# A two-branch attention kernel: linear branch with the projection folded into its key-value product, and an earlier split of the first row maxima

## Chip, cores and metric

The kernel runs on the 8 cores of one Trainium2 chip. Each core works on its own two images of the batch of 16, with no exchange between cores. The metric is the device time in microseconds (us) of the slowest core; lower is better.

## What is computed

Two layers follow each other. The first is softmax attention over the 1024 pixels of an image (128 channels, 8 heads of 16), with a residual. The second is a linear attention with two sides: the plain projections ("raw", r in the code) and the projections after a 5x5 depthwise and a grouped 1x1 convolution ("aggregated", a in the code). Cut to what matters:

```python
# first layer, per image, xs = pixels x channels
w = softmax(einsum('bshd,bthd->bsth', q, k) * SCALE, axis=2)
x = einsum('bsth,bthd->bshd', w, v) @ W_out + b_out + xs
# second layer
qkv = conv1x1(x, w_qkv)                                      # raw side
agg = conv1x1(depthwise5x5(qkv, w_dw), w_pw, groups=48)      # aggregated side
q, k, v = relu(..[:8]), relu(..[8:16]), pad(..[16:], ones)   # 16 heads of 8 on each side
out = einsum('bhde,bhen->bhdn', einsum('bhdn,bhen->bhde', v, k), q)
out = out[:, :, :-1] / (out[:, :, -1:] + EPS)                # divide by the padded row
return x + conv1x1(concat(raw, agg), w_proj)
```

## The kernel before

The order of everything is written out by hand in a text table, SCHEDULE. Each engine walks the same table and does its own share of every step, in order; semaphores join them. A step's place in the table therefore sets its place in each engine's queue. The table has three parts.

**Front.** Input loads, the first query and key products, and the row maxima of group 0. Softmax needs a shift by the row's maximum of the scores, so there are 256 `mx` steps: TensorE makes a 128 x 512 block of scores (L1146 for group 0, L1154 for the others) and VectorE reduces it (L1462). The 11 groups of queries are (image, half of the heads, columns). When a group's last maximum is taken, one more reduction makes `mx_col` (L1466), the unit `mxT` turns it into rows on TensorE (L982, in f32 with `ident`), and VectorE splits the negated rows into three bf16 parts with four operations (L1361 to L1368). The step `mx_rows` then has SP, the DMA-issuing engine, write the three parts with one DMA each (L852) into three extra rows of `q_stack`. A group's `scores` wait for that. SP's next steps, the stacked keys and queries of the second head half (`load_stack`, L779 and L782, six DMAs each), stand behind it in SP's queue.

**Slots 0 to 63.** Each slot holds two `scores` steps (TensorE, L1177), ScalarE's exponentials of them (L1278), and later a `weigh` (probabilities times values, L1193). Between them stand all other units: maxima of later groups, output projections, `qkv` of the second layer, convolution, and the raw side of image 0. In the slots all units share one PSUM bank, `misc`.

**Behind all attention** (the tail): the last image's convolution and both sides' linear attention, over eight banks in turn, and the stores.

The convolution has 25 taps for each channel tile and row piece, named (image, piece, tile). Some pieces have 20 taps on TensorE (L1041). The others are steps `dve` (one multiply-add on VectorE, L1491) and `pool` (a product on ScalarE, L1332, and an addition on GpSimd, L930). All taps of a piece and tile add into the same accumulator `dw`, so they run one after another. Pieces have 448 and 576 columns for image 0 and 448, 256 and 320 for image 1.

The linear branch, for side s in r, a and image b: units `svk` (key-value product by head, masked, L1414), `sden` and its reciprocal (L1077, L1420, L1422), `snum` (key-value product times queries, 128 x 512 for each half i, L1086, copied out of PSUM by ScalarE, L1247 and L1255), `l_wide` (the reciprocals spread over columns by ScalarE, L1312), `sdiv` (four transposes of it, L1091, and a VectorE product with the numerators, L1427), and `proj`: the product of `w_proj` with the raw side (L1104, may come early as `raw_half`) plus that with the aggregated side (L1098), added to x by VectorE (L1430) and stored (L858).

## Time and profile before

| | us |
|---|---|
| median of 3 runs | 340.47 (339.36 to 350.7) |
| the profiled execution's own time | 340.55 |
| its span (slowest core; the eight cores have 336.2 to 338.8) | 338.8 |
| VectorE busy | 289.1 (85%) |
| ScalarE busy | 239.6 (71%) |
| GpSimd busy | 160.4 (47%) |
| TensorE clock granted | full in all 40 slices |

The span runs from the first to the last instruction; 1.75 us of the execution's time lie around it. TensorE shows 323.0 us busy (95%), but its matmuls are pipelined and their ends are modelled, so that this is no measure of its work; the interval at which equal matmuls follow each other in the chain is. Times below are from the start of the span. The tail begins at about 275.7 us, behind the last `weigh`.

### The profile page before, as it was taken

The page shows a single profiled execution, that of the slowest core. Times are in us where ns is not written, and L with a number is a line of the kernel's source. Part 1 is how long each engine was busy: PE and PEld are TensorE (multiplying, and loading weights), DVE is VectorE, ACT ScalarE, POOL GpSimd, SP SyncE. Part 2 cuts the span into 40 slices and gives each one's busy share as a digit, 9 for nine tenths or more (in the row PEclk, how much of TensorE's full clock was granted, in tenths as well). Part 3 has the DMA queues.
Part 4 walks back from the last instruction along what each step waited for, and adds up shares of the span by engine and source line. Part 5 has one row for each costly group of instructions (what it writes and reads, how often), then busy time and mean ns, then how long its engine had stood idle before and what let it go on. Part 6 is the DMA issues. An engine that isn't in the chain of part 4 may idle for free.

```text
span 338.8 us, 6677 instructions; the slowest of 8 cores (336.2 to 338.8 us)
## 1 busy us (share of the span) xinstructions
PE 323.0 (95%) x2381; PEld 154.8 (46%) x2381; DVE 289.1 (85%) x516; ACT 239.6 (71%) x369; POOL 160.4 (47%) x146
## 2 busy tenths in 40 slices
PE   7878899999999999999999999998999999999996
PEld 2233534432333333333355443453556566667583
DVE  2678899999987989998898979899986789999954
ACT  1443756475867589997997989696998866657651
POOL 3633347600005013654768396956117658847810
PEclk9999999999999999999999999999999999999999
DMA  5477438000016610010330033000640032000001
GB/s 141 90 100 104 57 60 117 21 0 0 5 8 117 72 49 3 1 49 0 88 72 1 4 78 80 0 3 1 153 96 4 3 87 54 2 0 3 33 32 62
DMA packets 16615, 15.66 MB, mean 46 GB/s; under 512 B 6590, under 2 KB 13126, under 8 KB 16582
## 3 DMA queue, kind: packets, MB, share of 16 engines
q1 hardware_dynamic: 15960, 15.14, 22.6%
q8 instruction: 19, 0.31, 0.5%
q10 hardware_dynamic: 622, 0.10, 0.3%
q14 instruction: 14, 0.11, 0.1%
HBM read 1.76 MB, written 1.05 MB: 8 GB/s over the span
## 4 chain that ended last, share of the span: by engine, by line
PE 61%; DVE 25%; issue 4%; DMA 3%; SPq 3%; POOL 3%; ACT 1%; ACTq 0%; DVEq 0%; POOLq 0%
PE o_ps L1193 15%; PE st L1177 12%; DVE mx_half L1462 11%; PE mxs L1154 10%; DVE dw L1491 7%; PE misc L1041 6%; PE misc L1009 3%; POOL dw L930 3%; DMA bq<-in_L_conv_b_proj 2%; PE misc L1154 1%; PE misc L1003 1%; DMA q_stack<-dw 1%; SPq L782 1%; SPq L779 1%; PE mxs L1146 1%
## 5 line engine op out<-in xcount | busy, mean ns | idle before, releaser
L930 POOL TENSOR_TENSOR dw<-dw,dw_product 128x448 f32<-128x448 f32 (+3 forms) x102 | 121.4, 1203 | 95.7 <-ACT dw_product L1332 82.7
L1462 DVE TENSOR_REDUCE mx_half<-mxs 128x1 f32<-128x512 f32 x216 | 140.1, 680 | 20.2 <-PE mxs L1154 12.6
L1278 ACT ACTIVATE probs<-st 128x1024 f32<-128x1024 f32 x86 | 85.7, 1025 | 28.4 <-PE st L1177 27.3
L1154 PE MATMUL mxs<-k_stack,q_stack 96*128 96x512 bf16 x209 | 75.4, 383 | 5.1 <-DVE mx_half L1462 2.2
L1491 DVE SCALAR_TENSOR_TENSOR dw<-padded,w_dw_sb,dw 128x448 f32<-128x448 f32 (+3 forms) x98 | 76.2, 810 | 3.2 <-POOL dw L930 2.8
L1177 PE MATMUL st<-q_stack,k_stack 99*128 99x256 bf16 (+1 forms) x352 | 73.7, 321 | 0.3 <-ACT probs L1278 0.3
L1332 ACT ACTIVATE dw_product<-padded,w_dw_sb 128x448 f32<-128x448 f32 (+3 forms) x102 | 64.5, 662 | 5.1 <-POOL dw L930 4.8
L1154 PEld LDWEIGHTS mxs<-k_stack,q_stack 96*128 96x128 bf16 x209 | 19.4, 97 | 63.0 <-DVE mx_half L1462 44.2
L1193 PE MATMUL o_ps<-probs,v_sb 128*32 128x256 f32 (+1 forms) x480 | 45.8, 479 | 0.0
L1177 PEld LDWEIGHTS st<-q_stack,k_stack 99*128 99x128 bf16 x352 | 33.0, 98 | 25.7 <-issue 6.8
L1278 ACT ACTIVATE l_raw<-st 128x1024 f32<-128x1024 f32 x21 | 21.5, 1024 | 7.0 <-PE st L1177 6.2
L894 POOL TENSOR_TENSOR dw_product<-dw_product,dw 128x512 f32<-128x512 f32 x8 | 9.2, 1155 | 28.5 <-ACT dw_product L1213 28.5
L1041 PE MATMUL misc<-k_stack,conv_w 128*32 128x288 f32 (+2 forms) x360 | 22.2, 390 | 0.4 <-ACT q_raw L1225 0.3
L1278 ACT ACTIVATE q_agg<-st 128x1024 f32<-128x1024 f32 x21 | 21.6, 1026 | 0.8 <-PE st L1177 0.7
L918 POOL TENSOR_TENSOR conv_w<-own_channel,w_stack 128x1920 f32<-128x1920 f32 x1 | 3.4, 3422 | 37.4 <-DMA w_stack<-w_dw_sb 37.4
L1193 PEld LDWEIGHTS o_ps<-probs,v_sb 128*32 128x32 f32 x480 | 11.7, 108 | 16.9 <-issue 11.2
L1462 DVE TENSOR_REDUCE mx_half<-misc 128x1 f32<-128x512 f32 x27 | 18.4, 682 | 0.9 <-PE misc L1154 0.7
L1193 PE MATMUL o_ps<-l_raw,v_sb 128*32 128x256 f32 (+1 forms) x112 | 19.2, 496 | 0.0
L1193 PE MATMUL o_ps<-q_agg,v_sb 128*32 128x256 f32 (+1 forms) x112 | 19.0, 492 | 0.0
L1041 PEld LDWEIGHTS misc<-k_stack,conv_w 128*32 128x32 f32 x360 | 11.0, 108 | 10.8 <-issue 2.5
L1009 PE MATMUL misc<-x_all,w_qkv_t 128*128 128x512 f32 (+1 forms) x24 | 11.6, 562 | 0.4 <-DVE x_all L1405 0.4
L1154 PE MATMUL misc<-k_stack,q_stack 96*128 96x512 bf16 x27 | 10.3, 381 | 0.0
(241 smaller groups left out, 388.6 us busy)
## 6 DMA issues: line engine op xcount, KB each, us to landing
k_stack<-dw SPq DMA_DIRECT2D x24, 128.0 KB, 4.7
q_stack<-dw SPq DMA_DIRECT2D x48, 64.0 KB, 3.3
k_stack<-padded SPq DMA_DIRECT2D x32, 81.0 KB, 2.1
k_stack<-padded SPq DMA_DIRECT2D x16, 126.0 KB, 2.3
k_stack<-padded SPq DMA_DIRECT2D x16, 72.0 KB, 2.1
x_all<-in_x SPq DMA_DIRECT2D x4, 256.0 KB, 5.5
out<-x_all SPq DMA_DIRECT2D x3, 256.0 KB, 2.0
q_stack<-mx_part SPq DMA_DIRECT2D x18, 2.0 KB
```

Of the source, the lines that this page charges most:

```text
L894: pool.tensor_tensor(left, left, parts[b][:, PARTS * t, half(i)], ALU.subtract).then_inc(rest_ready, 1)
L918: pool.tensor_tensor(conv_w[:, :, :], own_channel[:, :].unsqueeze(1).broadcast_to(shape), w.unsqueeze(2).broadcast_to(shape), ALU.mult).th ...
L930: pool.tensor_tensor(acc, acc, dw_product[:, adds % PRODUCTS, 0:n], ALU.add).then_inc(pool_adds, 1)
L1009: return pe.matmul(to[:, 0:CHUNKS[b][n][1]], w_qkv_t[:, t, :], y[:, chunk(b, n)], start=True, stop=True)
L1041: ins = pe.matmul(grid(to[32 * j:32 * j + 32, 0:rows * SIDE]), conv_w[:, (j * CT + t) * TAPS + dx, :], image[:, r * rows:r * rows + rows, ...
L1154: pe.matmul(banks[COUNT.bank[step]], q_stack[0:STACK, hf, h, queried], k_stack[0:STACK, b, h, half(kh)], start=True, stop=True).then_inc(m ...
L1177: ins = pe.matmul(to, k_stack[0:STACK + PARTS, b, quad * QUAD + h, tile(kt)], q_stack[:, hf, quad * QUAD + h, at], start=True, stop=True)
L1193: ins = pe.matmul(o_ps[32 * h:32 * h + 32, 0:width(g)], v_sb[:, b, kt, c0:c0 + 32], moving, start=(kt == 0), stop=(kt == KT - 1))
L1278: act.activation(probs_of(s, i), st[:, heads, :], ACT.Exp, scale=SCALE).then_inc(probs_ready, 1)
L1332: act.activation(grid(to), taps_of(b, c, t, tap), ACT.Copy, scale=w_dw_sb[:, t, tap:tap + 1]).then_inc(product_ready, 1)
L1462: dve.tensor_reduce(mx_half[:, g % 2, at, kh:kh + 1], banks[COUNT.bank[step]], AX.X, ALU.max).then_inc(mx_taken, 1)
L1491: ins = dve.scalar_tensor_tensor(out=acc, in0=taps_of(b, c, t, tap), scalar=w, in1=acc, op0=ALU.mult, op1=ALU.add)
```

## The change

Three things change.

1. **Linear branch.** `num` is gone, with its ScalarE copy. The division is applied to the queries: `div` multiplies the spread reciprocals with `q_act` directly. The key-value product goes into the projection weights: `turn` transposes the masked 128 x 128 product (TensorE) and VectorE copies it into `vk_turned` (the buffer of `two_ones`); `fold` multiplies it with that side's `w_proj` (128 columns) and VectorE copies the result into `folded` (the buffer of `w_in_sb`). `proj` and its raw half use the folded weights. So 8 matmuls of 128 x 512 and 8 ScalarE copies go; 4 transposes, 4 matmuls of 128 columns and 8 VectorE copies of 128 x 128 come.
2. **First maxima.** For group 0 alone, the three bf16 parts are made from the 128 x 8 column, ahead of the turn; the turn is two bf16 matmuls giving 12 rows; one VectorE copy makes `first_rows`, and one DMA writes all three rows.
3. **The table is reordered.** Among other moves, `dve` taps go from 50 to 59 in the slots and from 51 to 47 in the tail, `pool` taps from 73 to 68 in the slots and stay 33 in the tail. In the slots the added `dve` taps are 7 of 448 columns (1.0) and 2 of 576 (0.1); the four that leave the tail are 2 of 448 (1.0), 1 of 320 (1.2) and 1 of 576 (0.1). The tail's `pool` taps change by -1 of 448 (1.0), -1 of 256 (1.1), +1 of 320 (1.2) and +1 of 576 (0.1). Three `warm` matmuls of the front go.

Four lines of the new table:

```diff
 # Slot 41.
-scores mx pool.0.0.1 osum.1.0 mx scores load_conv.1 mx mxT.1.2 l_wide.0.0
+scores*2 rturn.0.0 mx*2 osum.1.0 l_wide.0.0 mx
 # Slot 42.
-scores mx weigh mx rnum.0.1 mx scores mx pool.0.0.0 pool.0.0.1 mx rdiv.0.0 mx pool.0.1.0
+scores rfold.0.0 mx pool.0.1.0 mxT.1.2 mx weigh mx scores
```

The code:

```diff
+        vk_turned = two_ones[:, :]
+        folded = w_in_sb[:, :].rearrange("p (n c) -> p n c", c=C)
+
+        def folded_of(name, b):
+
+            return folded[:, b if name[0] == "r" else BATCH, :]
...
-                    sp.wait_ge(mx_parts_ready, g + 1)
+                    if g == 0:
+                        wait_unit_free(sp, "mxT", 0, 0)
+                        sp.dma_start(q_stack[STACK:STACK + PARTS, hf, quad * QUAD:quad * QUAD + QUAD, at],
+                                     first_rows[:, :]).then_inc(mx_rows_loaded[0], 16)
+                        continue
+                    sp.wait_ge(mx_parts_ready, g)
...
+                        pe.wait_ge(unit_b_ready, 1)
+                        pe.wait_ge(first_parts_ready, 1)
+                        rows = PARTS * QUAD
+                        for n in range(FIRST // 128):
+                            ins = pe.matmul(to[0:rows, tile(n)], first_parts[:, n * rows:n * rows + rows], unit_b[:, :],
+                                            start=True, stop=True)
+                        return ins
...
-                if name[1:] == "num":
+                if name[1:] == "turn":
+
                     wait_unit_free(pe, name[0] + "vk", b, 0)
-                    if side:
-                        wait_unit_free(pe, "aq", b, i)
-                    else:
-                        wait_unit_free(pe, "qkv", b, chunk_of(b, half(i).stop - 1))
-                    return pe.matmul(to, vk[side][:, :], q_act[side][:, half(i)], start=True, stop=True)
+                    return pe.transpose(to[:, 0:128], vk[side][:, :], ident[:, :])
+                if name[1:] == "fold":
+
+                    wait_unit_free(pe, name[0] + "turn", b, 0)
+                    wait_unit_free(pe, "w_proj", 0, 0)
+                    return pe.matmul(to[:, 0:C], vk_turned, w_proj_t[:, side, :], start=True, stop=True)
...
+                wait_unit_free(pe, "afold", b, 0)
                 wait_unit_free(pe, "adiv", b, min(i, 1))
                 at = proj_columns(b, i)
-                return pe.matmul(to[:, 0:at.stop - at.start], w_proj_t[:, 1, :], l_agg[:, at], start=False, stop=True)
+                return pe.matmul(to[:, 0:at.stop - at.start], folded_of("afold", b), l_agg[:, at], start=False, stop=True)
 
             def raw_product(b, i, to):
 
+                wait_unit_free(pe, "rfold", b, 0)
                 wait_unit_free(pe, "rdiv", b, min(i, 1))
                 at = proj_columns(b, i)
-                pe.matmul(to[:, 0:at.stop - at.start], w_proj_t[:, 0, :], l_raw[:, b, at], start=True, stop=False)
+                pe.matmul(to[:, 0:at.stop - at.start], folded_of("rfold", b), l_raw[:, b, at], start=True, stop=False)
...
                     if t == 0:
+                        if b:
+                            for at in range(HALVES):
+                                wait_unit_free(act, "rdiv", b - 1, at)
                         ins = act.activation(q_act[0][:, chunk(b, n)], src[:, 0:size], ACT.Relu)
...
                 if name == "aq":
                     act.wait_ge(pv_done, ALL_SLOTS)
+                    if b:
+                        wait_unit_free(act, "adiv", b - 1, i)
                     ins = act.activation(q_act[1][:, half(i)], src, ACT.Relu)
...
-                if name == "rnum":
-                    if b:
-                        act.wait_ge(pv_done, ALL_SLOTS)
-                    ins = act.copy(l_raw[:, b, half(i)], src)
-                if name == "anum":
-                    if b:
-
-                        wait_unit_full(act, "proj", b - 1, i)
-                    else:
-
-                        wait_unit_free(act, "w_pw", 0, 0)
-                    ins = act.copy(l_agg[:, half(i)], src)
...
-                    need(dve, mx_rows_loaded[p], g // 2 * PARTS * 16)
+                    if g == 0:
+                        dve.tensor_copy(first_rows[:, :], src[0:PARTS * QUAD, 0:FIRST]).then_inc(dve_freed, 1)
+                        return
+                    need(dve, mx_rows_loaded[p], 16 * row_transfers(g - 2))
...
                 if name in ("rdiv", "adiv"):
                     to = l_agg[:, half(i)] if name == "adiv" else l_raw[:, b, half(i)]
-                    wait_unit_free(dve, name[0] + "num", b, i)
-                    ins = dve.tensor_tensor(to, src, to, ALU.mult)
+                    side = "ra".index(name[0])
+                    if side:
+                        wait_unit_free(dve, "aq", b, i)
+                        if b:
+                            wait_unit_full(dve, "proj", b - 1, i)
+                    else:
+                        wait_unit_free(dve, "qkv", b, chunk_of(b, half(i).stop - 1))
+                        if b:
+                            dve.wait_ge(pv_done, ALL_SLOTS)
+                    ins = dve.tensor_tensor(to, src, q_act[side][:, half(i)], ALU.mult)
+                if name in ("rturn", "aturn"):
+                    at = TURNS.index(key)
+                    if at:
+                        before = TURNS[at - 1]
+                        wait_unit_full(dve, before[0][0] + "fold", before[1], 0)
+                    else:
+                        for n in range(BATCH):
+                            dve.wait_ge(fills_loaded[n], 16)
+                    ins = dve.tensor_copy(vk_turned, src[:, 0:128])
+                if name in ("rfold", "afold"):
+
+                    wait_unit_full(dve, "v", 1, 1)
+                    if name == "afold" and b:
+                        for at in range(HALVES):
+                            wait_unit_full(dve, "proj", b - 1, at)
+                    ins = dve.tensor_copy(folded_of(name, b), src[:, 0:C])
...
+            dve.wait_ge(const_step, IDENT_STEPS)
+            dve.tensor_copy(unit_b[:, :], ident[:, :]).then_inc(unit_b_ready, 1)
...
+                    if n + 1 == mx_to(1):
+                        n, by_tile = blocks(0), "p (t h) -> p t h"
+                        column, left = [x.rearrange(by_tile, h=QUAD) for x in (mx_col[:, 0, 0:n], first_rest[:, 0:n])]
+                        part = [first_parts[:, 0:PARTS * n].rearrange("p (t i h) -> p t i h", i=PARTS, h=QUAD)[:, :, i, :]
+                                for i in range(PARTS)]
+                        dve.wait_ge(mx_col_ready, 1)
+                        dve.tensor_scalar(part[0], column, -1.0, None, ALU.mult).then_inc(first_part0_ready, 1)
+                        dve.wait_ge(first_part0_ready, 1)
+                        dve.scalar_tensor_tensor(out=left, in0=column, scalar=-1.0, in1=part[0], op0=ALU.mult,
+                                                 op1=ALU.subtract).then_inc(first_rest_ready, 1)
+                        dve.wait_ge(first_rest_ready, 1)
+                        dve.tensor_copy(part[1], left).then_inc(first_part1_ready, 1)
+                        dve.wait_ge(first_part1_ready, 1)
+                        dve.tensor_tensor(part[2], left, part[1], ALU.subtract).then_inc(first_parts_ready, 1)
```

**SP in the front**, from the first stacked keys and queries to those of the second head half. Before:

```order
L779 DMA k_stack<-dw 16x4x1024 x6
L782 DMA q_stack<-dw 16x4x512 x6
L852 DMA q_stack<-mx_part 1x4x256 x3
L779 DMA k_stack<-dw 16x4x1024 x6
L782 DMA q_stack<-dw 16x4x512 x6
L836 DMA w_dw_sb<-in_L_conv_w_dw 128x1x25
```

Now:

```order
L796 DMA k_stack<-dw 16x4x1024 x6
L799 DMA q_stack<-dw 16x4x512 x6
L869 DMA q_stack<-first_rows 3x4x256
L796 DMA k_stack<-dw 16x4x1024 x6
L799 DMA q_stack<-dw 16x4x512 x6
L853 DMA w_dw_sb<-in_L_conv_w_dw 128x1x25
```

The three DMAs of the parts have become one of 3 x 4 x 256; the order is otherwise the same.

**VectorE in the front**, from the last maximum of group 0 to the first of group 1. Before:

```order
L1462 TENSOR_REDUCE mx_half<-mxs 128x1
L1466 TENSOR_REDUCE mx_col<-mx_half 128x8
L1361 TENSOR_SCALAR mx_part<-st 4x256
L1363 SCALAR_TENSOR_TENSOR mx_rest<-st,mx_part 4x256
L1366 CAST mx_part<-mx_rest 4x256
L1368 TENSOR_TENSOR mx_part<-mx_rest,mx_part 4x256
L1462 TENSOR_REDUCE mx_half<-mxs 128x1
L1462 TENSOR_REDUCE mx_half<-o_ps 128x1
```

Now:

```order
L1520 TENSOR_REDUCE mx_half<-mxs 128x1
L1524 TENSOR_REDUCE mx_col<-mx_half 128x8
L1532 TENSOR_SCALAR first_parts<-mx_col 128x2x4
L1534 SCALAR_TENSOR_TENSOR first_rest<-mx_col,first_parts 128x8
L1537 CAST first_parts<-first_rest 128x2x4
L1539 TENSOR_TENSOR first_parts<-first_rest,first_parts 128x2x4
L1388 CAST first_rows<-st 12x256
L1520 TENSOR_REDUCE mx_half<-mxs 128x1
L1520 TENSOR_REDUCE mx_half<-o_ps 128x1
```

The four splitting operations work on 128 x 8 instead of 4 x 256 and stand ahead of the turn; one cast of the turned rows follows it.

**TensorE at the end of the program**, from the last key-value product. Before:

```order
L1066 MATMUL st<-v_nm,k_nm 128x129 x8
L1050 MATMUL st<-dw,w_pw_t 128x512
L1077 MATMUL st<-k_sums,q_agg 128x16 x4
L1086 MATMUL mxs<-q_agg,vk 128x512
L1077 MATMUL mxs<-k_sums,q_agg 128x16 x4
L1104 MATMUL o_ps<-l_raw,w_proj_t 128x512
L1091 MATMUL misc<-ident,k_nm 128x128 x4
L1086 MATMUL st<-q_agg,vk 128x512
L1098 MATMUL o_ps<-l_agg,w_proj_t 128x512
L1091 MATMUL st<-ident,k_nm 128x128 x4
L1104 MATMUL st<-l_raw,w_proj_t 128x256 x2
L1098 MATMUL st<-l_agg,w_proj_t 128x256 x2
```

Now:

```order
L1096 MATMUL st<-v_nm,k_nm 128x129 x8
L1080 MATMUL st<-dw,w_pw_t 128x512
L1113 MATMUL mxs<-ident,vk 128x128
L1107 MATMUL mxs<-k_sums,q_agg 128x16 x4
L1118 MATMUL o_ps<-w_proj_t,two_ones 128x128
L1107 MATMUL st<-k_sums,q_agg 128x16 x4
L1138 MATMUL st<-l_raw,w_in_sb 128x512
L1123 MATMUL st<-ident,k_nm 128x128 x8
L1131 MATMUL st<-l_agg,w_in_sb 128x512
L1138 MATMUL mxs<-l_raw,w_in_sb 128x256
L1131 MATMUL mxs<-l_agg,w_in_sb 128x256
L1131 MATMUL misc<-l_agg,w_in_sb 128x256
```

The two matmuls of L1086 (`anum`) are gone; a transpose of `vk` (L1113, `aturn`) stands ahead of the first denominators (L1107) and a 128-column product with `w_proj_t` (L1118, `afold`) between the two. Both transposes of reciprocals (L1123, `adiv`) now stand together ahead of the projections (L1131, L1138).

## Rows read from the trace of the kernel before

**Rows 1.** Busy us and instructions of each engine by stretch, TensorE clock, DMA share, GB/s

```profile
20.00:100.00 80.00, 74.34 (x488) 32.42 (x487) 72.12 (x138) 47.15 (x69) 23.22 (x20) 1.00 0.31 45
100.00:200.00 100.00, 99.58 (x595) 39.27 (x593) 87.89 (x157) 85.43 (x119) 48.30 (x39) 1.00 0.21 41
200.00:275.70 75.70, 73.48 (x773) 37.45 (x770) 66.07 (x105) 63.66 (x87) 43.22 (x32) 1.00 0.21 47
275.70:322.00 46.30, 45.48 (x404) 30.36 (x405) 44.88 (x78) 30.91 (x72) 34.14 (x34) 1.00 0.10 26
322.00:338.80 16.80, 13.54 (x79) 9.64 (x77) 8.18 (x18) 5.58 (x14) 1.56 (x2) 1.00 0.13 47
```

**Rows 2.** Chain that ended last, in the front: start us, us, work

```profile
21.91 0.18 DVE mx_col L1466
...
22.22 0.39 PE st L982 x2
...
22.64 0.42 DVE mx_part L1361
...
24.29 0.69 SPq L852
...
26.32 0.63 SPq L779
...
34.25 3.88 DMA q_stack<-dw
```

**Rows 3.** Timeline of VectorE, front: start, us, work, [idle before <- releaser]

```profile
26.31 0.69 DVE L1462 TENSOR_REDUCE mx_half<-mxs 128x1 f32<-128x512 f32 x1 [2.05 <-PE mxs L1154]
...
38.60 1.89 DVE L1462 TENSOR_REDUCE mx_half<-mxs 128x1 f32<-128x512 f32 x3 [0.94 <-PE mxs L1154]
```

**Rows 4.** Lines L1086 and L1255: count, ns min/median/max, first and last start

```profile
L1086 PE MATMUL misc<-q_raw,vk x4: 590/592/594, 185.0 to 190.7; 128*128 128x512 f32 x4
...
L1255 ACT COPY l_agg<-mxs x2: 586/586/586, 303.3 to 329.4; 128x512 f32<-128x512 f32 x2
```

**Rows 5.** Chain that ended last, in slots 39 to 46

```profile
185.01 1.29 DVE mx_half L1462 x2
...
194.30 2.70 PE misc L1041 x38
```

**Rows 6.** Prices: groups by line and form (xcount, busy us, mean ns); the copy of `vk`

```profile
L1091 PE MATMUL st<-ident,k_nm 128*128 128x128 f32 x16 | 2.4, 274 | 0.0
...
L1466 DVE TENSOR_REDUCE mx_col<-mx_half 128x8 f32<-128x16 f32 x6 | 1.0, 170 | 0.2
...
L1414 DVE TENSOR_TENSOR vk<-st,same_head x2: 278/282/285, 310.2 to 327.1; 128x128 f32<-128x128 f32 x2
```

**Rows 7.** Taps: groups by form, all taps of L1491, and its busy time in the tail

```profile
L1491 DVE SCALAR_TENSOR_TENSOR dw<-padded,w_dw_sb,dw 128x448 f32<-128x448 f32 x50 | 43.5, 884 | 1.7 <-POOL dw L930 1.5
...
L1491 DVE SCALAR_TENSOR_TENSOR dw<-padded,w_dw_sb,dw 128x320 f32<-128x320 f32 x20 | 13.4, 688 | 1.5 <-POOL dw L930 1.3
...
L930 POOL TENSOR_TENSOR dw<-dw,dw_product 128x320 f32<-128x320 f32 x12 | 11.9, 992 | 7.6 <-DVE dw L1491 4.9 <-ACT dw_product L1332 2.5
...
L1491 DVE SCALAR_TENSOR_TENSOR dw<-padded,w_dw_sb,dw 128x576 f32<-128x576 f32 x12 | 11.9, 996 | 0.1
...
L1491 DVE SCALAR_TENSOR_TENSOR dw<-padded,w_dw_sb,dw x98: 388/678/1825, 109.5 to 325.7; 128x448 f32<-128x448 f32 x50, 128x320 f32<-128x320 f32 x20, 128x256 f32<-128x256 f32 x16, 128x576 f32<-128x576 f32 x12
...
275.70:322.00 46.30, 34.28 (x47) 1.00 0.10 26
```

**Rows 8.** Timeline of GpSimd in the tail

```profile
309.29 10.01 POOL L930 TENSOR_TENSOR dw<-dw,dw_product 128x320 f32<-128x320 f32 x10 [0.61 <-ACT dw_product L1332]
```

**Rows 9.** Chain that ended last, at the end

```profile
323.97 0.89 PE st L1059 x8
...
328.42 0.95 PE mxs L1086 x2
...
331.56 0.86 PE st L1086 x2
```

187 lines of the change are left out of this document (98 added, 89 removed).

## Prediction

> **What bounds the kernel now.** I read the stretches first, then the chain of work that ended last, then single lines. In the stretches the reader is to compare TensorE and VectorE, the first and third pair of numbers behind the length [rows 1]. From 20 to 100 us both are nearly full, and VectorE is idle for 80.00 - 72.12 = 7.9 us. From 100 to 275.7 us TensorE shows nearly no idle time, VectorE 12.1 + 9.6 = 21.7 us. From 275.7 to 322 us VectorE is busy for 44.88 of 46.30 us, mostly with taps (34.28 us, 47 instructions) [rows 7]. Behind 322 us nothing is full, and a chain of dependent steps sets the end.
>
> The chain shows what ends last in each part. In the front it goes through SP's queue: the column of maxima is done at 22.09 us, the first DMA of the parts is issued at 24.29, the second half's keys follow at 26.32, and their queries land at 34.25 + 3.88 = 38.13 [rows 2]. VectorE, which is to reduce those heads' maxima, stood idle for 0.94 us until 38.60 [rows 3]. It had also waited 2.05 us until 26.31, for the first half's stacks, which this change doesn't touch. In slots 39 to 46, VectorE's work holds the chain from 185.01 to 194.30 us [rows 5]. At the end TensorE holds it, and both `anum` matmuls stand in it [rows 9].
>
> The sum below is made against the profiled execution's own time, 340.55 us (the span of 338.8 and 1.75 around it). That is 0.08 over the median of the runs shown, so it carries over to the median as it is.
>
> **Front.** Between the column and the first issue lie 24.29 - 22.09 = 2.20 us, and the three issues take 26.32 - 24.29 = 2.03, or 0.68 each [rows 2]. Now four operations on 128 x 8 come first. The nearest row is the reduction that writes 128 x 8, 0.17 us [rows 6]; with about 0.03 between operations I take 0.20 each, 0.80. Then come the turn, 0.39, the cast of 256 columns out of PSUM, 0.42 like the first of the old split's operations [rows 2], and 0.2 for the hand-overs: 1.81. One issue of 0.68 follows. So SP reaches the second half's keys 2.20 + 2.03 - 1.81 - 0.68 = 1.74 us sooner. VectorE can use only what it lost there, 0.94 us; before that it works off its queue from 26.31 on. I take **-0.94**. The bounds are 0, if VectorE's later work merely closes up behind another wait, and -1.74. TensorE's turn now waits some 0.8 us longer, with `q.0.1` and `v.0.1` queued behind it; their stacks are wanted far later than the first scores, and the first scores stand behind seven maxima of group 1 in TensorE's queue, which VectorE begins at 26.31 [rows 3]. The `unit_b` copy and the three `warm` matmuls lie in time in which both engines wait for input: nothing. If that cover were gone, the copy would cost some 0.28, as the copy of `vk` does [rows 6].
>
> **Linear branch in the slots (raw side of image 0).** Each `num` is one matmul of 512 columns in two passes; at the end of the chain two passes follow in 0.86 us [rows 9]. Two go, 1.72. A transpose comes, 2.4 / 16 = 0.15 [rows 6], and a fold. A fold is 128 columns in two passes; eight such passes follow in 0.89 [rows 9], so it is 0.22. TensorE gains 1.72 - 0.37 = 1.35. But the old matmuls ran from 185.0 to 190.7 us [rows 4], within the time in which VectorE held the chain [rows 5], and VectorE gets two copies of 0.28 there. So the bounds are -1.35 and +0.56, and I take half of the gain, **-0.7**, because TensorE holds the chain again from 194.30 on. The two ScalarE copies of 0.59 [rows 4] go too; ScalarE is idle for 14.6 us between 100 and 200 us, so they count nothing.
>
> **Taps and copies on VectorE.** In the slots nine taps come: 7 of 448 columns at 0.884 and 2 of 576 at 0.996 [rows 7], 8.2 us, and with the two copies 8.7. I cost them at nothing: they stand mostly in the last 25 slots, and the cover is the 9.6 us idle between 200 and 275.7 us and the 12.1 before. Without cover they cost up to 8.7. What VectorE would then be late with is `den` and `wout`, on which `qkv` and all later taps wait. In the tail, where VectorE sets the pace, four taps go: 2 x 0.884 + 0.688 + 0.996 = 3.45. Four copies of the 128 x 128 products come before the end chain, at 0.28 each like the copy of `vk` [rows 6], 1.12. The net is **-2.33**. Its bounds are -3.45, if the copies fall into gaps, and +0.3, the change of GpSimd's tail work (below).
>
> The taps on VectorE show 388 to 1825 ns, while even their widest form has a mean of 996 [rows 7]: some are stretched to nearly double. No row names what stretched them. The Trainium skill ("SBUF — State Buffer", Who interferes with whom) says that a VectorE instruction with two SBUF inputs and a GpSimd instruction that reads SBUF cannot run side by side; the one that comes second stands still. By that rule the moved taps would cost more than their mean where GpSimd is busy. The trace's spread fits it, and the second rival takes it up. By the means the nine taps are 8.2 us, with each stretched to the longest row 9 x 1.825 = 16.4.
>
> **End.** The last chain held `anum` twice, 0.95 + 0.86 = 1.81 us [rows 9]. Now a turn (0.15) and a fold (0.22) stand between the denominators, so **-1.44**. The bounds are -1.81, if both fall into waits, and 0, if VectorE's two copies there delay the reciprocals by as much.
>
> **Sum.** -0.94 - 0.7 - 2.33 - 1.44 = -5.4, so 340.55 - 5.4 = **335.1 us**, 1.6% under the median.
>
> **Rivals.** *The tail follows GpSimd.* From 309.29 on GpSimd added ten times without a gap, 10.01 us [rows 8], with VectorE's last taps of the same accumulators around it. Its tail taps lose 448 + 256 columns and gain 320 + 576, so 192 more; the 320-column addition takes 0.992 [rows 7], 0.0031 for each column at most, so up to +0.6, and I take +0.3. In the last piece it gets one addition more. If that run sets the end of the tail, VectorE's shorter list gives nothing: -2.33 becomes +0.3, and the time 337.8. For it speaks that the run stood in the way at all; against it, that GpSimd is idle for 12.2 us of that stretch [rows 1] and starts when VectorE lets it.
>
> *VectorE falls behind in the slots.* The 8.7 us added there lie in gaps that are mostly shorter than a tap, and in the stretch where VectorE already holds the chain at times. If none of it is hidden, the time is 335.1 + 8.7 = 343.8, slower than before. It decides the sign when more than 5.4 of the 8.7 us stay open. By the rule named above this comes sooner, since each tap moved beside GpSimd's additions grows. Against it speaks TensorE's share between 100 and 275.7 us, and 21.7 us of VectorE's idle time there.
>
> *Everything closes up.* The bounds' good ends in front, slots, tail and end give -1.74 - 1.35 - 3.45 - 1.81 = -8.35, so 332.2.
>
> *The front gives nothing.* If VectorE only waits elsewhere, the sum is 336.0, near the forecast.
>
> **How the numbers follow.** The forecast's own case, 333 to 336.5, with the front's rival in it, gets 0.47; everything closing up, 330.5 to 333, 0.22; the GpSimd run, 336.5 to 339, 0.16; VectorE behind, above 339, 0.12; still faster 0.03. Eight in ten lie between 331.0 and 339.5. About 2%, 6.8 us, is what a measurement of this kernel can tell from no change; faster by that means under 333.7. This holds for the third rival, for the rest below, and for about a fifth of the forecast's case: 0.35. Slower by over 2%, above 347.3, needs VectorE's backlog with stretched taps: 0.04. The rest is 0.61.
>
> **What would show it.** In the new profile the keys' issue near 24.6 instead of 26.32 and no wait before 37.7 us would bear out the front; no TensorE idle time between 200 and 270 us and a last `weigh` near 274 the slots; some 2.3 us less of VectorE's full stretch the tail; and 1.4 us less from the last `vk` to the last store the end. The forecast is wrong if the last `weigh` ends later than 275.7, if GpSimd's run holds the chain up to the last `anm`, or if TensorE waits at the folded weights.

## The result, and the profile after

The changed kernel takes **345.8 us** in the median (344.69 to 347.3) where the kernel before takes 340.25: a ratio of 1.0164, with a 95% interval of 1.0128 to 1.0199. The prediction was 335.1, in a range of 331.0 to 339.5. Executions in which one core ends far behind the rest are left out of such a ratio where a kernel also has others; on record the changed kernel had no other, and a second sample of it (`c1_after_again`, below) gives 340.62 us and 1.0016 (0.9973 to 1.0059). So the change made nothing faster, and the 5.4 us went somewhere.

Where, is seen by core. These are span and mean granted TensorE clock in the profiled execution after the change:

```profile
core 0: 338.0 us, clock 0.990
core 1: 336.8 us, clock 0.989
core 2: 335.0 us, clock 0.995
core 3: 343.1 us, clock 0.965
core 4: 334.6 us, clock 0.994
core 5: 345.6 us, clock 0.960
core 6: 338.6 us, clock 0.978
core 7: 338.6 us, clock 0.978
```

The cores with the lowest clocks have the longest spans. The kernel ends with its slowest core, so one core that loses its clock decides. The page of core 5 shows the loss (PEclk, in tenths over 40 slices):

```profile
PEclk9555999999999999999999999999999999998999
```

Before, this line had no digit under 9. Here are the same stretches of core 5 and, behind "...", of core 4 (the columns are those of [rows 1]):

```profile
8.00:10.00 2.00, 0.00 (x0) 0.00 (x0) 0.00 (x0) 0.47 (x1) 0.00 (x0) 1.00 0.57 152
10.00:34.00 24.00, 23.37 (x56) 9.08 (x57) 11.19 (x22) 6.05 (x14) 8.76 (x9) 0.50 0.33 58
...
8.00:10.00 2.00, 2.00 (x6) 0.50 (x6) 0.94 (x2) 1.26 (x2) 0.64 (x1) 1.00 0.63 192
10.00:34.00 24.00, 20.96 (x113) 9.78 (x112) 19.79 (x40) 10.63 (x21) 12.30 (x14) 1.00 0.71 102
```

Core 5 has a clock of 0.50, that is 1.2 GHz, from 10 to 34 us and gets 56 matmuls done where core 4 gets 113. The timeline of TensorE shows what came ahead of it, on core 5 first:

```profile
6.95 1.02 PE L970 MATMUL st<-x_all,conv_w 128*128 128x512 f32 x2
10.63 2.15 PE L1180 MATMUL mxs<-probs 16*128 16x512 f32 x4 [2.66 <-ACT probs L1251]
...
7.90 1.13 PE L1180 MATMUL mxs<-probs 16*128 16x512 f32 x4
```

It waited 2.66 us for ScalarE, which waited for the bias; the same four matmuls then take 2.15 us in place of 1.13. Core 4 got its bias earlier and didn't wait.

Core 4 answers to the rows of before. Its stretches (against [rows 1], each cut at the end of its last `weigh`):

```profile
20.00:100.00 80.00, 75.86 (x485) 31.72 (x489) 72.45 (x140) 46.73 (x65) 25.08 (x19) 1.00 0.37 62
100.00:200.00 100.00, 98.09 (x592) 38.38 (x588) 88.53 (x160) 82.59 (x114) 44.17 (x36) 1.00 0.10 27
200.00:272.56 72.56, 71.58 (x764) 36.68 (x763) 64.27 (x110) 62.36 (x87) 40.12 (x30) 1.00 0.20 47
272.56:318.90 46.34, 44.48 (x398) 30.36 (x399) 42.86 (x76) 29.40 (x68) 34.29 (x35) 0.96 0.09 21
318.90:334.60 15.70, 12.52 (x81) 9.61 (x79) 9.93 (x23) 3.77 (x9) 1.30 (x2) 0.99 0.19 68
```

From 100 to 200 us TensorE is busy 98.09 us instead of 99.58: the two raw `num` products are gone, and what they took has become idle time (with the new linear branch alone, e6 below, it is 98.08). In the tail the clock is 0.96 and not 1.00, and TensorE and VectorE are both less busy in the same 46.3 us.

The front's chain on core 4, VectorE first, then SP's queue (against [rows 2]):

```profile
20.15 0.17 DVE L1524 TENSOR_REDUCE mx_col<-mx_half 128x8 f32<-128x16 f32 x1
20.36 0.17 DVE L1532 TENSOR_SCALAR first_parts<-mx_col 128x8 bf16<-128x8 f32 x1
...
20.97 0.17 DVE L1539 TENSOR_TENSOR first_parts<-first_rest,first_parts 128x8 bf16<-128x8 f32 x1
21.59 0.41 DVE L1388 CAST first_rows<-st 12x256 bf16<-12x256 f32 x1 [0.46 <-PE st L1005]
...
22.03 0.82 SPq L869 DMA_DIRECT2D q_stack<-first_rows  x1
22.90 3.79 SPq L796 DMA_DIRECT2D k_stack<-dw  x6
```

From the end of the column (20.32) to the second half's keys it is 2.58 us, where it was 4.23.

The tail holds a part of what the prediction missed. First TensorE on core 0 of the kernel before, then on core 4 after the change:

```profile
298.92 1.96 PE L1077 MATMUL st<-k_sums,q_agg 128*128 128x16 f32 x16
300.73 1.10 PE L1086 MATMUL st<-q_agg,vk 128*128 128x512 f32 x2
301.79 0.63 PE L1091 MATMUL st<-ident,k_nm 128*128 128x128 f32 x4
...
295.44 1.85 PE L1107 MATMUL st<-k_sums,q_agg 128*128 128x16 f32 x16
297.14 0.31 PE L1113 MATMUL st<-ident,vk 128*128 128x128 f32 x1
299.08 0.63 PE L1123 MATMUL st<-ident,k_nm 128*128 128x128 f32 x4 [1.63 <-ACT k_nm L1339]
```

Before, `anum` (L1086) stood between the denominators and the spread of their reciprocals (`k_nm` here), and covered the time that VectorE and ScalarE need for these. After, TensorE waits 1.63 us there, and its clock falls to half 1.0 us behind the wait (core 4):

```profile
296.00:300.00 4.00, 2.37 (x22) 2.20 (x22) 3.93 (x12) 2.92 (x7) 2.07 (x3) 1.00 0.00 0
300.00:304.00 4.00, 4.00 (x14) 3.30 (x13) 3.96 (x8) 1.40 (x4) 2.01 (x3) 0.57 0.02 4
```

The clock falls so on five of the eight cores (0, 1, 2, 4 and 5), in or soon behind waits of 1.49 to 1.66 us. Cores 6 and 7 go to 0.81 at 305 us and to half only at 311, and core 3 keeps 1.00 behind 1.65 us. Before, no core fell there.

### The profile page after: what moved, and what is told of

Read it like the earlier page. It is cut to its first block, busy times and chain, and to the rows that moved or that the text cites. A ratio compares the mean times of both kernels' runs of the same rounds, so it can differ in the third digit from the quotient of the medians.

```text
span 345.6 us, 6671 instructions; the slowest of 8 cores (334.6 to 345.6 us)
## 1 busy us (share of the span) xinstructions
PE 330.9 (96%) x2374; PEld 157.8 (46%) x2374; DVE 290.1 (84%) x531; ACT 232.6 (67%) x356; POOL 156.5 (45%) x144
## 4 chain that ended last, share of the span: by engine, by line
PE 72%; DVE 20%; issue 3%; DMA 3%; ACT 1%; ACTq 1%; SPq 0%; DVEq 0%
PE o_ps L1227 15%; PE st L1211 12%; PE mxs L1188 12%; DVE mx_half L1520 8%; DVE dw L1563 6%; PE misc L1071 5%; PE misc L1039 3%; PE mxs L1180 2%; DMA bq<-in_L_conv_b_proj 2%; PE misc L1188 2%; PE misc L975 1%; PE misc L970 1%; PE misc L1033 1%; PE misc L1054 1%; PE st L970 1%
## 5 line engine op out<-in xcount | busy, mean ns | idle before, releaser
L952 POOL TENSOR_TENSOR dw<-dw,dw_product 128x448 f32<-128x448 f32 (+3 forms) x100 | 117.5, 1188 | 121.4 <-ACT dw_product L1359 101.8
L1563 DVE SCALAR_TENSOR_TENSOR dw<-padded,w_dw_sb,dw 128x448 f32<-128x448 f32 (+3 forms) x100 | 75.3, 781 | 3.4 <-POOL dw L952 2.7
L1188 PE MATMUL mxs<-k_stack,q_stack 96*128 96x512 bf16 x208 | 74.3, 383 | 3.7 <-DVE mx_half L1520 2.9
L1359 ACT ACTIVATE dw_product<-padded,w_dw_sb 128x448 f32<-128x448 f32 (+3 forms) x100 | 62.5, 658 | 7.6 <-POOL dw L952 7.1
L1520 DVE TENSOR_REDUCE mx_half<-misc 128x1 f32<-128x512 f32 x28 | 19.1, 681 | 1.1 <-PE misc L1188 1.1
L1180 PE MATMUL mxs<-probs 16*128 16x512 f32 x14 | 11.8, 1111 | 2.7 <-ACT probs L1251 2.7
L1039 PE MATMUL misc<-x_all,w_qkv_t 128*128 128x512 f32 (+1 forms) x28 | 12.9, 543 | 0.3 <-DVE x_all L1435 0.3
L1320 ACT COPY o_sb<-o_ps 128x256 f32<-128x256 f32 (+1 forms) x11 | 5.2, 471 | 9.6 <-PE o_ps L1227 9.5
```

The source lines that it names most:

```text
L952: pool.tensor_tensor(acc, acc, dw_product[:, adds % PRODUCTS, 0:n], ALU.add).then_inc(pool_adds, 1)
L1039: return pe.matmul(to[:, 0:CHUNKS[b][n][1]], w_qkv_t[:, t, :], y[:, chunk(b, n)], start=True, stop=True)
L1180: pe.matmul(banks[COUNT.bank[step]], qf[rows, tile(qt)], kf[rows, half(kh)], start=True, stop=True).then_inc(mx_full, 1)
L1188: pe.matmul(banks[COUNT.bank[step]], q_stack[0:STACK, hf, h, queried], k_stack[0:STACK, b, h, half(kh)], start=True, stop=True).then_inc(m ...
L1359: act.activation(grid(to), taps_of(b, c, t, tap), ACT.Copy, scale=w_dw_sb[:, t, tap:tap + 1]).then_inc(product_ready, 1)
L1520: dve.tensor_reduce(mx_half[:, g % 2, at, kh:kh + 1], banks[COUNT.bank[step]], AX.X, ALU.max).then_inc(mx_taken, 1)
```

## Experiments

In what follows a core that kept its clock is one with a mean clock of 0.994 or more. Such cores end at 337.0 us in the kernel before (median of the runs beside `e1_warm9`). A "fall" is a stretch in which the granted clock is 0.50; falls are counted in the profiled execution, out of eight cores. Ratios are against the kernel before, measured beside each group of runs; as the groups ran on different chips, medians of different groups compare only roughly.

**The warm matmuls at the start.** The change has seven ahead of the first keys where nine stood.

```diff
 e1: -warm*7 kf.0.0 ...                +warm*9 kf.0.0 ...               (changed kernel)
 e2: -warm*8 load_x.0 warm kf.0.0 ...  +warm*6 load_x.0 warm kf.0.0 ... (kernel before)
 e3: -k.0.0 mx*2 k.0.1 ...             +k.0.0 warm*4 mx*2 k.0.1 ...     (changed kernel)
```

> The changed kernel with nine warm matmuls ahead of the first keys instead of seven, as the kernel before has them; nothing else differs. Theory A (the two missing warm matmuls cost the TensorE clock: with them gone TensorE has only about 1 us of work at the full clock behind it when it stops for the bias, and on one or two cores the clock then goes to half for 20 to 24 us): every core keeps the granted clock at 1.00 from 10 to 20 us, no core's mean clock is under 0.975, and the slowest core ends at 336 to 339 us, since the cores of the changed kernel that keep their clock end at 333 to 338. Theory B (the order of the steps behind the wait, or the split of the first maxima, does it): one or two cores per run still lose their clock in the front and the time stays at 344 to 347. Theory C (chance of a core, whatever the kernel): as B.

> The kernel before with seven warm matmuls ahead of the first keys instead of nine; nothing else differs. Theory A (the two missing warm matmuls cost the clock): one or two cores per run lose the clock behind the wait for the bias, the granted clock of such a core is 0.5 from about 10 to 30 us and its span some 10 us longer, so that the time is 346 to 350. Theories B and C (the order behind the wait, or chance): 339.5 to 341, all cores at a mean clock of 0.99 or more, as before.

> The changed kernel with its seven warm matmuls at the start and four more between the first half of the second-head keys (k.0.0) and the first maxima, where TensorE waits for the bias. Theory A, and with it that any work in or just ahead of the wait keeps the clock: 336 to 339 us, clock 1.00 from 10 to 20 us on all cores; a core whose bias lands early pays up to 4 x 0.22 us, 0.9 us. If only work ahead of the rise of the clock counts: some cores still lose it, 344 to 347. Theory B (order behind the wait): 344 to 347.

Measured: e1 340.88 us (1.0003 to 1.0057), e2 340.42 (1.0000 to 1.0032), e3 341.39 (0.9976 to 1.0050). e2 speaks against theory A: with two warm matmuls less the kernel before keeps its clock behind waits of up to 1.61 us for the bias, and its cores that keep their clock end at 337.0 as ever. e3, which fills the wait for the bias alone, gained nothing: in five of its ten executions a core is at 0.970 or less. e1 looked like A's support until the unchanged kernel was measured again:

> The changed kernel, nothing edited. In its first four executions one core each lost its clock at 10 us for some 20 us (span 342.9 to 345.6, the others at 333 to 338.6), but a core with nine warm matmuls has done the same in the two runs before this one (e5, e8). If the seven warm matmuls make it the rule: six or more of its executions again have a core at a mean clock of 0.965 or less, and the time is 344 to 347. If those first executions were unlucky: such a core in one to four of ten, and the time 340 to 342, as e1_warm9.

It came out at 340.62 us, 0.26 from e1. A core lost its clock for long in four of the ten executions (mean clock 0.960 to 0.970), not in all. The four on record may have drawn badly, but that is not shown: at four in ten, four of four come by chance once in some forty samples. The two warm matmuls are not shown to be the cause, nor quite cleared: with seven a core is at 0.970 or less in four of ten (c1) and two of ten executions (c2, below), with nine in three of eight (e1) and none of ten (e4, below). Nor is such a loss new: beside c1 eight of the 29 executions of the kernel before have a single core at 0.966 to 0.975, and they end at 345 to 350 us. What the change adds must lie in falls that come in every execution, and in the profiles of the changed kernel, e1 and e3 these are in the tail: on 7 (two of them late), 8 and 6 of 8 cores (c1: 7), against none in the kernel before and e2.

**The tail.**

```diff
-aturn.0.0 dve.1.0.0 adiv.0.1
+aturn.0.0 warm*6 dve.1.0.0 adiv.0.1
```

> As e1_warm9, and six warm matmuls in the tail between the transpose of the first agg product (aturn) and the second half's spread (adiv), where TensorE waits 1.63 us for ScalarE's spread of 1/den at 297.5 in the changed kernel; the granted clock there goes to 0.72 to 0.84 in the ten us behind it on most cores. Theory T (that wait costs the clock in the tail): the granted clock is 1.00 from 300 to 320 on all cores, and the slowest core ends 1.5 to 3 us ahead of e1_warm9, at 333.5 to 336. Theory U (the tail's clock falls for another reason, or VectorE bounds the tail so that the clock costs nothing there): within 1 us of e1_warm9.

> The changed kernel with e4's six warm matmuls in the tail and its own seven at the start, so that it stands against e4_tail_warm (nine) in the start alone and against c1_after_again in the tail alone. If the start's two matter: a core with a mean clock of 0.97 or less in most executions, 342 to 344. If not: as e4_tail_warm, 337 to 338.5. In either case cores that keep their clock end at 333 to 334, and the clock is 1.00 from 298 to 305 on all cores.

e4 took 337.8 us (0.9920 to 0.9986), 3.1 less than e1 from six matmuls that compute nothing; c2 took 339.03 (0.9932 to 0.9982), 1.6 less than c1. On no core of either does the clock fall in the tail up to the last `vk`, and in the nine later kernels that keep the six matmuls none falls between 296 and 308 us. Theory T holds in this: filling the wait ends the falls there. The 1.6 us are the surer size, since in e1's profile two cores are also at 0.81 from 309 us on, which e4's doesn't show. TensorE on core 3 of e4, and its clock there:

```profile
296.88 0.31 PE L1113 MATMUL st<-ident,vk 128*128 128x128 f32 x1
297.03 1.46 PE L1164 MATMUL st<-ident 128*128 128x512 bf16 x6
298.84 0.63 PE L1123 MATMUL st<-ident,k_nm 128*128 128x128 f32 x4 [0.35 <-ACT k_nm L1339]
...
300.00:304.00 4.00, 4.00 (x22) 3.30 (x21) 3.96 (x8) 2.76 (x9) 2.41 (x3) 1.00 0.01 4
```

The spread still comes at 298.84, but the wait is 0.35 us and the four us from 300 hold 22 matmul records instead of 14. The Trainium skill ("TensorE: Matmul & The Clock Gate", HAM oscillation — how this bites in real kernels) describes bursts of matmuls between waits, in which the clock drops in the wait and the next burst starts slow. This tail agrees in part: on core 1 of the changed kernel the clock fell in the wait, at 298.8 us (it waited from 298.39 to 300.04), while on core 4 the burst began at 1.00 and fell 1.0 us into it. Over the four us it is 0.57 behind the wait of 1.63 us and 1.00 behind 0.35.

c2 has the changed kernel's front and slots, so its clean cores price the prediction's terms. Core 3 of the kernel before, then core 3 of c2 (first scores, last `weigh`, last `vk`; spans 337.0 and 333.0):

```profile
27.56 0.38 PE L1177 MATMUL st<-q_stack,k_stack 99*128 99x256 bf16 x2
...
272.91 1.05 PE L1193 MATMUL o_ps<-probs,v_sb 128*32 128x256 f32 x16
...
322.95 2.06 PE L1066 MATMUL st<-v_nm,k_nm 128*128 128x129 f32 x16
...
27.29 0.38 PE L1211 MATMUL st<-q_stack,k_stack 99*128 99x256 bf16 x2
...
271.67 1.05 PE L1227 MATMUL o_ps<-probs,v_sb 128*32 128x256 f32 x16
...
320.48 1.95 PE L1096 MATMUL st<-v_nm,k_nm 128*128 128x129 f32 x16
```

From the first scores to the end of `weigh` it is 246.40 and 245.43 us, so -0.97; on to the end of `vk` 51.05 and 49.71, -1.34; to the end of the span 11.99 and 10.57, -1.42. With 0.27 ahead of the first scores (which lie between 26.6 and 28 us from core to core) these are the 4.0 us between the two cores. On core 4 of the changed kernel, with its fall, the tail's 49.71 are 51.37: 1.66 us more, and 0.3 more than before. All of the fall is paid because the tail's chain has changed hands. On core 3 of the kernel before it runs over VectorE's taps, and from 307.55 to 320.95 us over GpSimd's additions with three more taps between. On core 3 of c2 (start us, us, work) ScalarE's spread is the last step that isn't TensorE's; from 299.26 us on the chain is TensorE's up to the last `vk`, as it is on core 4 of the changed kernel from 299.08 on:

```profile
297.89 1.24 ACT k_nm L1339 x2
...
299.26 0.63 PE st L1123 x4
...
302.28 1.73 PE st L1054 x8
...
320.65 1.79 PE st L1096 x16
```

**The parts alone.** e5 has both parts and the front in the order of before; e6 the old split and the old front with the new linear branch; both have e4's matmuls in the tail. e7 is the kernel before with the new split.

```diff
 e5: ahead of slot 0   -warm*7 kf.0.0 ... mx_rows.0 mx   +warm*8 load_x.0 warm kf.0.0 ... warm mx*2  (as before)
 e6: as e5, and the edits for g == 0 (SP, TensorE, VectorE) taken back
 e7: kernel before, with the edits for g == 0
```

> Both parts of the change, but the steps ahead of the first scores stand in the order of the kernel before (its fourteen warm matmuls in their places, the first maxima between the same projections), and with e4's six warm matmuls in the tail. It tells the order of the front from the new split of the first maxima. Theory O (the order of the front, warm matmuls among it, loses the clock at 10 to 27 us): no core's clock falls between 10 and 20 us, at most short falls as before at the turn of the maxima, and the slowest core ends at 334 to 335, the time at 336 to 337. Theory S (the split itself does it, since TensorE now waits 1.97 us for first_parts where it waited 0.99 us for mx_col): falls at 15 to 27 us on about half of the cores, the time at 337.5 to 339 as e4_tail_warm.

> The linear branch's change alone: the first maxima are split behind the turn as in the kernel before and the front stands in its order, all slots and the tail are those of the changed kernel, with e4's six warm matmuls. By the sum of the prediction the split is worth 0.94 us and the linear branch with the reorder 4.47; so this is 0.9 us above e5_front_as_before, near 337, on cores that keep their clock 334.4. Rival (the split is worth nothing, since VectorE's backlog takes it): the same time as e5 within 0.3 us.

> The split of the first maxima alone, put into the kernel before, whose order of steps is kept throughout (the linear branch is the old one). By the prediction 0.94 us less than before: 339.2 where before is 340.1. Rival (worth nothing): 340.1. By theory S of the run above: clock lost behind the turn, the time over 342.

e5 338.59 us (0.9901 to 0.9979), e6 340.32 (0.9912 to 1.0017), e7 340.32 (0.9994 to 1.0043). Neither theory on the front came out whole: with the old order no core falls between 12 and 20 us (O), but four of eight fall behind the turn, where TensorE now waits 1.80 us (S), and one fell at 11 us behind 1.64 us for the bias. In e7, which has the old order and nothing of the linear branch, five of eight fall at the turn, against one before and two each in e2 and e6, which have the old split. Cores that keep their clock show the parts: e7 336.8, e6 334.1, e5 334.0 against 337.0. By stretches, core 0 of e6 takes 246.49 us from the first scores to `weigh`, as before, and core 1 of e7 245.87, 0.5 less; the other cores agree (e6 246.0 to 246.5, e7 245.8 to 246.0, before 246.2 to 246.8). So the raw `num` alone gives nothing in the slots and the split alone some 0.6. c2 has 0.97 there; where the rest comes from, these two runs don't show. The split's gain is lost again with the falls at the turn: e7 is no faster.

**The waits of the front.** Three kernels on e4 fill other places:

```diff
 e8: +five warm among the first maxima (one behind kf.0.1, two behind load_x.1, ..., two in mx*5 to v.0.0; one of the old ones stays)
 c3: -v.0.0 warm mxT.0.0    +v.0.0 warm*7 mxT.0.0
 c4: e8, +k.0.0 warm*4 ..., +v.0.0 warm*5 mxT.0.0
```

> e4_tail_warm with five more warm matmuls among the first maxima between 11 and 19 us, where TensorE is busy but with products of 16 rows. Theory M (a stretch of first maxima alone lets the clock fall at 15 to 16.5 us, as on cores 0, 2 and 6 of e4): no fall at 15 to 20 us; the time 336 to 337.5. Rival (the wait of 1.97 us at the turn, or the idle time at the start, is what costs the clock): falls stay on two to four cores, 338; and five warm matmuls cost up to 5 x 0.22 = 1.1 us where nothing hides them.

> e4_tail_warm with six more warm matmuls right ahead of the turn of the first maxima, where TensorE waits 1.97 us for first_parts; the first maxima stay as they are. If that wait causes the falls at 21 to 24 us: none is left there, those at 15 to 16.5 us stay (two or three cores), 337 to 338. If it doesn't: falls on two or three cores there as in e4. Six matmuls at 0.22 us take 1.3 of the 1.97 us, so they cost nothing where the clock is full.

> All waits filled at once: nine warm matmuls at the start, four in the wait for the bias, five among the first maxima, four more ahead of the turn, six in the tail. If every loss of clock comes from TensorE's own idle or thin stretches: no core falls to half between 10 and 330 us in the profile, the median is 335.5 to 336.5 and it beats the kernel before by over 1%. If losses stay that no filling reaches (the pairs of cores at 0.81 in the tail, single cores at 10 us): fast executions at 335.7, the others at 338 to 345, median 337 to 339.

e8 took 339.34 us (0.9895 to 0.9984), c3 339.68 (0.9957 to 1.0011), c4 337.95 (0.9926 to 0.9964). In c3 no core falls at the turn, where two did in e4, but two still fall at 15 to 16 us; its other executions mostly have a core at 337 to 338.5. In e8 none falls at 15 to 27 us, though the turn still waits 1.47 us; one core fell at 11 us behind 1.45 us for the bias. In c4 none falls between 10 and 330 us. Its clean cores end at 334.4, 1.0 over e4's 333.4: that is what the fillers cost. The fall at 15 us is the odd one. Core 0 of e4, with the clock in the last but two columns:

```profile
8.00:15.50 7.50, 7.50 (x29) 2.55 (x29) 5.62 (x10) 3.01 (x5) 5.81 (x6) 1.00 0.52 102
15.50:22.50 7.00, 7.00 (x24) 3.40 (x22) 5.08 (x12) 1.73 (x5) 2.92 (x3) 0.52 0.69 109
```

TensorE never stopped there. It was at the first maxima from 8 us on, and core 3, with the same work 0.1 us later, kept its clock. So falls are not bound to idle time; what in that stretch brings them stays open.

**Filling with less, and by order.**

```diff
 d1: e8, +k.0.0 warm*3 mx*2 k.0.1
 d2: d1, -lift.1.0 qkv.1.5 ... aturn.0.0 warm*6 ... adiv.0.1   +aturn.0.0 lift.1.0 qkv.1.5 ... adiv.0.1
 d3: kernel before, +nine warm in the front (three behind k.0.0, four among the maxima, two ahead of mxT.0.0)
 d4: e6 with the front of d3
```

> e8_warm_in_maxima with three more warm matmuls in the wait for the bias, and none ahead of the turn: five warm matmuls less than c4_all_filled, whose cores with a full clock ended at 334.4 where e8's ended at 333.7. If the wait for the bias is what is left in e8 (its core 0 fell at 11 us behind 1.45 us of idle time): no fall between 10 and 330 us, cores at 333.6 to 334, median 336 to 336.8, below c4. If not: single cores at 340 again and a median of 337.5 to 339.

> As d1_filled_lean, but in the tail no warm matmul stands in the wait for the spread; two steps of useful work do, a lifted piece and a projection (lift.1.0 and qkv.1.5, 1.3 us of TensorE), taken from right ahead of the denominators. If it is only the missing cover that costs the clock: no fall at 298 to 305, as d1, and the time is that of d1 or up to 0.5 us less, since the work is needed anyway. If what fills the wait must be dense: falls of the clock there return, and with them 1.5 us or more.

> The kernel before with nine more warm matmuls in the front: three in the wait for the bias, four among the first maxima, two ahead of the turn. It tells how much of the gain over before comes from filling alone. If filling only keeps what the changed kernel would lose: 339.5 to 340.5, as before (its clean cores end at 337.0 already; nine matmuls of 0.22 us cost at most 2 us where nothing hides them), so that the gain of d1 is the change's. If before loses to the same falls: 338.5 to 339.

> The linear branch's change alone (e6_linear_alone) with the front of d3_before_filled: tells what the split of the first maxima is worth once the clock is held. e7 and e6 put it at 0.2 to 0.7 us on cores that keep their clock; so this ends 0.3 to 0.7 us above d1_filled_lean, at 336.5 to 337.3. Rival: the old split waits only 0.99 us at the turn, needs less filling and ends at or below d1.

d1 took 337.86 us (0.9915 to 0.9956); in twelve executions no core has a mean clock under 0.994, and none falls in the front or in the tail of the profile. With e8, which differs by the three matmuls in the bias wait alone and had two of ten executions with a single core at 0.970 or less, that speaks for this wait as the place; the two ran on different chips, and e3 filled this wait without gain, so it is not shown. d2 took 338.99 (0.9949 to 1.0016): six of eight cores fall in the tail again. On core 0 TensorE still waits 0.91 us there, and the clock is 0.50 from 300 us on:

```profile
299.84 1.09 PE L1123 MATMUL st<-ident,k_nm 128*128 128x128 f32 x4 [0.91 <-ACT k_nm L1339]
...
300.00:304.00 4.00, 4.00 (x15) 3.64 (x15) 3.68 (x8) 1.21 (x5) 1.76 (x2) 0.50 0.01 4
```

But here the clock had fallen at 298.7 us, 0.2 us ahead of that wait, in the work that was to fill it; on core 6 too it fell before, at 298.4. On the other four it fell at 299.9 to 301.0, in or behind waits of 0.95 to 1.01 us. So the wait alone isn't the cause in d2. Its two steps fill less of the wait than six warm matmuls, and are other work too; the run doesn't tell these apart. d3 and d4 failed as controls: 346.08 us (1.0142 to 1.0232) and 344.79 (1.0103 to 1.0198). In the old order the extra matmuls brought falls that begin at 15 to 17 us on six and three cores, and at 38 to 44 us on five and seven; even core 7 of d3, the one without a fall, took 247.9 us from the first scores to `weigh` where before has 246.4. Why is open. So it stays unmeasured what filling alone would give the kernel before; its clean cores at 337.0 bound that, since the clean cores of d1 end at 334.25.

**What is left in d1.** Most of its executions have a core or two at 336. In the profile, two cores fall at 181 us. The clock of core 1:

```profile
178.00:181.00 3.00, 2.99 (x23) 2.29 (x22) 2.96 (x6) 1.13 (x2) 1.07 (x1) 1.00 0.01 1
181.00:185.00 4.00, 4.00 (x35) 1.53 (x37) 3.49 (x7) 2.49 (x4) 3.61 (x4) 0.57 0.01 2
```

```diff
 d5: d1, slot 40:  -conv.0.8 pool.0.0.0 weigh   +pool.0.0.0 weigh conv.0.8
 d6: d1, slot 40:  +warm*2 conv.0.8
```

> As d1_filled_lean, and in slot 40 the weighing of the values (weigh) stands ahead of the first pieces of the convolution (conv.0.8), where it stood behind. In d1 one or two cores of an execution end at 336 instead of 334; in the profile two such cores fall to half for 3.4 us at 181 us, in a stretch of small products (denominators of 16 columns from 178, then the convolution's), with no idle time over 0.4 us. If that stretch is the cause: no fall at 180 to 190 on any core, all cores at 333.5 to 334.6, median 336 to 336.6. If not: one or two cores at 336 in most executions again, median 337.9.

> As d1_filled_lean, with two warm matmuls of 128 rows and 512 columns ahead of conv.0.8 in slot 40, at about 180.5 us. If the stretch of small products is the cause of the fall at 181: no fall there, median 336.5 to 337, since two matmuls cost 0.4 us of TensorE, which is full there. If not: 337.9 and more.

d5 took 338.12 us (0.9945 to 0.9974), and one core falls at 181 as before: order didn't help. d6 took 336.95 (0.9916 to 0.9966): no core falls between 10 and 330 us, and four of its seven executions lie between 336.45 and 336.95. The other three still have a core at 336 to 337. d6 has the lowest median of all, but beside it the kernel before took 339.5 us where it took 340.36 beside d1, and against these d6 is not ahead of d1; that the two matmuls gain anything is not shown.

## Why the prediction was wrong, step by step

By stretches, on the cores that set the two profiled times (core 0 before, core 5 after):

| | before | after | change | forecast |
|---|---|---|---|---|
| up to the first scores | 29.16 | 38.09 | +8.93 | nothing |
| to the end of the last `weigh` | 246.53 | 245.43 | -1.10 | -0.94 - 0.7 |
| to the end of the last `vk` | 51.07 | 51.38 | +0.31 | -2.33 |
| to the end of the span | 12.04 | 10.70 | -1.34 | -1.44 |

**The step that failed** is a TensorE wait priced by the work queued behind it alone, with no term for TensorE's clock. It failed in three places.

In the tail it is "The net is **-2.33**": +0.31 in the table. `anum` was counted as a gain where it stood in the end chain, and image 0's `anum` not at all, though it covered the spread. With the wait of 1.63 us came the clock: between `weigh` and `vk` the changed kernel gains nothing (51.37 against 51.05 us) where the same kernel with that wait filled gains 1.34 (c2). The sum also took VectorE to set the tail's pace after the change as before; TensorE does, from 299 us on.

At the turn it is "TensorE's turn now waits some 0.8 us longer, with `q.0.1` and `v.0.1` queued behind it; their stacks are wanted far later": the clock falls there on five of eight cores (e7).

At the start the sum has no term at all: the wait for the bias (1.85 us on core 0 before, at the full clock) stayed in the base as it was. Core 5 waited 2.66 us for it and then ran at half from 10.3 to 34 us. This is the largest part of what lies between 335.1 and 345.8 us. What makes this loss come or stay away is open. Single cores of the kernel before lose as much in some executions, so it isn't shown to come from the change.

- **Front, -0.94.** The mechanism held: the keys go 4.23 - 2.58 = 1.65 us sooner (1.74 was worked out), and VectorE's 0.94 us of waiting are gone. The turn's wait grew from 0.99 to 1.97 us, 0.98 (0.8 was said). When the split is made alone (e7), the stretch from the first scores to `weigh` is some 0.6 us shorter, not 0.94, and its ratio is 1.0018.
- **Slots, -0.7.** Wrong: 0 (e6, 246.49 against 246.40). Its own reservation fits, that the old matmuls ran while VectorE held the chain; their time became TensorE's idle time. Of the 0.97 us found in the slots of c2, some 0.6 is the front's term, arriving later (e7).
- **Warm matmuls, "nothing".** No cost is shown in the medians, although I suspected them first: e2 (1.0000 to 1.0032) and e1 against c1. That they make the long loss more frequent in the changed kernel is not excluded.
- **Taps on VectorE, hidden.** Held: the slots grew nowhere (e6, c2). Nor did the moved taps stretch: their median is 679 ns on core 3 of c2 against 678 in [rows 7], the longest 1584 against 1825.
- **Tail, -2.33.** Mis-sized even with the clock kept: -1.34. Between the same marks of the two cores 3 the four taps that left took 2.20 us with them (36.48 to 34.28), not 3.45, and VectorE as a whole is busy only 0.85 us less (48.07 to 47.22). And in c2 the chain leaves VectorE at 298 us and TensorE holds it up to the last `vk`, so a shorter VectorE list could give no more.
- **End, -1.44.** Right: -1.42 (c2), and 10.67 against 11.99 us, -1.32, on core 4 of the changed kernel.
- **The rivals.** GpSimd's run stood in the chain before, as the first rival had it, but not in c2's behind 299 us. VectorE's backlog, the rival with the right sign, was not it: the slots didn't grow. The clock was no rival at all, and it should have been.
- **The base.** The sum was made against core 0, whose 338.8 us held 1.85 us of waiting for the bias; clean cores end at 337.0. There -5.4 would have meant 331.6; c2's clean cores reach 333.35, a gain of 3.65, with six matmuls added that the change doesn't have.

What is not settled: why the first sample of the changed kernel had a long loss in all four executions and the second in four of ten, and whether the tail's falls come from the idle time itself or from thin work around it (d2).

## What to carry to other kernels

A product that leaves TensorE's queue may have been the cover of a wait elsewhere: before counting it as a gain, read what TensorE does in its place, and price a new wait of 1 to 2 us with the clock behind it. On eight cores the slowest counts, so a loss that hits each core only sometimes is paid nearly every time; look at the clock of every core, not at the mean. A few matmuls that compute nothing can be worth 1.6 us or more (c2 against c1; e4 against e1 3.1), but they are no cure everywhere (d3).

## What the runs showed of the hardware

The clock fell in or behind waits of 0.95 us (d2, core 5) to 2.66 us, yet not at each: core 0 of the kernel before kept 1.00 behind 1.85 us. Of the waits for the bias in all profiles, the three over 2.3 us each had a fall in or behind them, and so had four of the ten between 1.0 and 1.9 us. It also fell with TensorE fully busy (e4, core 0).

A third value was shown. In e6 two cores stay at 0.81 from 310 us on while the other two of their die keep theirs. Core 3, then core 0:

```profile
310.00:338.00 28.00, 24.60 (x152) 17.39 (x151) 18.15 (x36) 9.89 (x22) 8.87 (x10) 0.81 0.11 39
...
310.00:336.00 26.00, 21.38 (x154) 15.08 (x153) 18.48 (x38) 10.04 (x22) 9.21 (x11) 0.99 0.12 42
```

It cost core 3 some 3.4 us (337.8 against 334.4, the core beside it on the die). The Trainium skill ("TensorE: Matmul & The Clock Gate", Seeing it yourself) names 13/16 of the full clock as the step of a current limiter that takes a whole die; the value agrees, 0.81, but here it held for two cores of four, and the measurement decides.
